# Windowed attention in blocks of 64 tokens: half-size score tiles in one layer of a twelve-layer decoder

### Which function is being tuned?

```python
def _L1_attn_ref(x, qkv_w, qkv_b, proj_w, proj_b, rel_bias):
    NUM_HEADS, WINDOW = 16, 64
    B, S, D = x.shape                      # 16, 128, 128
    H, W = (NUM_HEADS, WINDOW)
    hd, nW = D // H, S // W                # 8, 2
    scale = 1.0 / np.sqrt(hd)
    xw = x.reshape(B, nW, W, D)
    qkv = (xw @ qkv_w + qkv_b).reshape(B, nW, W, 3, H, hd)
    q, k, v = (qkv[..., 0, :, :], qkv[..., 1, :, :], qkv[..., 2, :, :])
    attn = jnp.einsum('bnqhd,bnkhd->bnhqk', q, k) * scale
    attn = attn + _rel_pos_bias(rel_bias, W)[None, None]
    attn = jax.nn.softmax(attn, axis=-1)
    out = jnp.einsum('bnhqk,bnkhd->bnqhd', attn, v).reshape(B, S, D)
    return out @ proj_w + proj_b
# x = _layernorm(x + _L1_attn_ref(x, ...))
```

### Which lines change?

In L1_attn each score tile holds only the 64 keys of the query's own window. Two score products of 64 queries x 256 columns (4 heads x 64 keys) go to the two halves of the partitions of a bank. The bias table is loaded without its -1e30 parts, into a tile of its own. Bias add, maximum, exponentials, multiplication, and the copies out of PSUM work on 256 columns of a unit instead of 512. One 128 x 128 transposition turns two heads, so a unit has two instead of four. The values are projected for each window onto both halves of the partitions, and the value products take 64 queries at a time. In `PT_ACT` the copies of units 0 and 1 of a step go from ScalarE to VectorE. Ahead of the first layer VectorE makes a small table with four copies.

```diff
-PT_ACT = {"h8": (3,), "h8p": (0, 1, 3), "h8r": (1, 2, 3)}
+PT_ACT = {"h8": (3,), "h8p": (3,), "h8r": (1, 2, 3)}
...
@@ load_first
+                elif layer.kind == "h8p":
+                    a, n = cols[layer.name]["relpos"]
+                    sp.dma_start(w[layer.name][:, :], dram[layer.name][:, 0:a]).then_inc(w_in[layer.name], 16)
+                    of = dram[layer.name][:, a:a + n].rearrange("p (h k) -> p h k", k=S)
+                    for half in range(2):
+                        rows = slice(WINDOW * half, WINDOW * half + WINDOW)
+                        sp.dma_start(near[rows, :, :], of[rows, :, rows]).then_inc(near_in, 16)
@@ make_tables
+            for half in range(2):
+                rows = slice(WINDOW * half, WINDOW * half + WINDOW)
+                for j in range(2):
+                    dve.tensor_copy(pair_pick[rows, j, :], value_pick[rows, 2 * j + half, :])
@@ run_loop
+                near = sb(tag + "near", [P, 16, WINDOW], scope=scope)
+                pair_pick = sb(tag + "pair_pick", [P, 2, D], scope=scope)
+            def wide(kind):
+                return 4 * WINDOW if kind == "h8p" else 512
@@ TensorE: project
+                        elif name == "v" and kind == "h8p":
+                            for at in range(2):
+                                for half in range(2):
+                                    mm = pe.matmul(bank[WINDOW * half:WINDOW * half + WINDOW, at * D:(at + 1) * D], XT[:, b, at * WINDOW:(at + 1) * WINDOW], W(s, "Wv"), start=True, stop=True)
@@ TensorE: scores
+                            if kind == "h8p":
+                                for m in two:
+                                    group = slice(32 * (i + m - n), 32 * (i + m - n) + 32)
+                                    for at in range(2):
+                                        near_rows = slice(WINDOW * at, WINDOW * at + WINDOW)
+                                        mm = pe.matmul(heads_view(bank_of("scores", m)[near_rows, 0:4 * WINDOW], 4), QK[group, plan.ring(s, 2), 0, near_rows],
+                                                       Kz[group, plan.ring(s, 2), :, near_rows], start=True, stop=True)
+                                    mm.then_inc(sems["scores_ready"], 1)
+                                return
@@ TensorE: second
-                            for j in range(4):
+                            for j in range(2 if kind == "h8p" else 4):
                                 mm = pe.transpose(bank[:, j * S:(j + 1) * S], Pb[:, n % PB, j * S:(j + 1) * S], ident)
@@ TensorE: values
+                        elif kind == "h8p":
+                            for at in range(2):
+                                keys = slice(at * WINDOW, (at + 1) * WINDOW)
+                                for p in range(2):
+                                    for j in range(4):
+                                        mm = pe.matmul(value_bank[32 * j:32 * j + 32, keys], Vm[:, plan.ring(s, 3), 2 * at + p, 32 * j:32 * j + 32],
+                                                       PT[:, (n - 3 + j) % PT_RING, p * S + at * WINDOW:p * S + (at + 1) * WINDOW], start=p == 0, stop=p == 1)
@@ ScalarE: front, turned
-                            heads, width = (2, 256) if kind == "h64m" else (4, S)
+                            heads, width = (2, 256) if kind == "h64m" else (4, WINDOW) if kind == "h8p" else (4, S)
...
-                            act.activation(PT[:, n % PT_RING, :], bank_of("second", n)[:, :], ACT.Copy).then_inc(sems["pt_act"], 1)
+                            act.activation(PT[:, n % PT_RING, 0:wide(kind)], bank_of("second", n)[:, 0:wide(kind)], ACT.Copy).then_inc(sems["pt_act"], 1)
@@ VectorE: take, front, back
+                        elif name == "v" and kind == "h8p":
+                            op = dve.tensor_tensor(Vm[:, plan.ring(s, 3), :, :].rearrange("p (a j) d -> p a j d", a=2),
+                                                   heads_view(bank[:, 0:2 * D], 2).unsqueeze(2).to_broadcast([P, 2, 2, D]),
+                                                   pair_pick[:, :, :].unsqueeze(1).to_broadcast([P, 2, 2, D]), ALU.mult)
...
-                                    add = W(s, "relpos").rearrange("p (e u k) -> p u e k", e=4, u=4)[:, i, :, :]
+                                    wait_once(dve, near_in, 32)
+                                    add = near[:, :, :].rearrange("p (e u) k -> p u e k", e=4)[:, i, :, :]
...
-                                dve.tensor_tensor(of, heads_view(bank[:, :], heads), add, ALU.add).then_inc(sems["moved"], 1)
+                                dve.tensor_tensor(of, heads_view(bank[:, 0:wide(kind)], heads), add, ALU.add).then_inc(sems["moved"], 1)
...
-                            dve.tensor_copy(PT[:, n % PT_RING, :], bank_of("second", n)[:, :]).then_inc(sems["pt_dve"], 1)
+                            dve.tensor_copy(PT[:, n % PT_RING, 0:wide(kind)], bank_of("second", n)[:, 0:wide(kind)]).then_inc(sems["pt_dve"], 1)
@@ GpSimd: probabilities
-                            p = heads_view(Pb[:, n % PB, :], heads)
-                            pool.tensor_tensor(p, p, along(rinv[:, n % PB, 0:heads], 512 // heads), ALU.mult).then_inc(sems["norm_done"], 1)
+                            p = heads_view(Pb[:, n % PB, 0:wide(kind)], heads)
+                            pool.tensor_tensor(p, p, along(rinv[:, n % PB, 0:heads], wide(kind) // heads), ALU.mult).then_inc(sems["norm_done"], 1)
```

More of the change, by code:

```diff
@@ L683, in load_given, with load_first @@
             sp.dma_start(to[:, :, :].rearrange("p a n -> p (a n)"), of).then_inc(given_in[name], 16)
+        near_in = sem("near_in")
         qkv_in, bias_in, table_in, tables_ready, ones_ready = (sem(n) for n in ("qkv_in", "bias_in", "table_in", "tables_ready", "ones_ready"))
-        def load_first(sp, w, given):
+        def load_first(sp, w, given, near):
             first = LOOP_A[0].name
@@ L716, in load_first, with make_tables @@
             sp.dma_start(kept["wq"][:, :, :].rearrange("p c d -> p (c d)"), dram["L2_ffn"]).then_inc(w_in["L2_ffn"], 16)
-        def make_tables(dve, w, qpe, kpe):
+        def make_tables(dve, w, qpe, kpe, pair_pick):
             pe_t = part(const, "const", "pe")
@@ L903, in _ @@
                     if not last_loop:
-                        load_first(sp, w, given)
+                        load_first(sp, w, given, near)
                     else:
@@ L1440, in front @@
                             if kind in STAGES["moved"]:
-                                of = heads_view(Pb[:, n % PB, :], heads)
+                                of = heads_view(Pb[:, n % PB, 0:wide(kind)], heads)
                                 if kind == "h8p":
-                                    add = W(s, "relpos").rearrange("p (e u k) -> p u e k", e=4, u=4)[:, i, :, :]
+                                    wait_once(dve, near_in, 32)
+                                    add = near[:, :, :].rearrange("p (e u) k -> p u e k", e=4)[:, i, :, :]
                                 else:
@@ L1572, in _ @@
                     else:
-                        make_tables(dve, w, qpe, kpe)
+                        make_tables(dve, w, qpe, kpe, pair_pick)
                     for n in plan.slots():
@@ L1707, in decoder_kernel @@
             for layer in LOOP_A:
-                w[layer.name] = sb("w_" + layer.name, [P, sum(n for _, n in cols[layer.name].values())], scope=scope)
+                n = cols[layer.name]["relpos"][0] if layer.kind == "h8p" else sum(n for _, n in cols[layer.name].values())
+                w[layer.name] = sb("w_" + layer.name, [P, n], scope=scope)
             given = {"ctxT": sb("ctx_t", [P, G, S], scope=scope), "mask_bk1": sb("mask_1", [P, G], U8, scope=scope)}
```

### Where does the old version spend its time?

One profiled execution on the slowest core, in us unless ns is written; L12 is line 12 of the kernel. 1 busy time (PEld: TensorE's weight loads), 2 busy tenths in 40 slices (PEclk: granted clock), 3 DMA queues, 4 the chain that ended last, 5 costly groups with the idle time before them and its releaser, 6 DMA issues. The chain is left out here.

```text
span 1871.7 us, 41569 instructions
## 1 busy us (share of the span) xinstructions
PE 1676.0 (90%) x14697; PEld 1230.0 (66%) x14697; DVE 1455.6 (78%) x3913; ACT 1246.9 (67%) x4817; POOL 767.0 (41%) x928
## 2 busy tenths in 40 slices
PE   8999999999888898789999999607988999999998
PEld 7886558889655565336678887305555677776667
DVE  6667886777888899898867777688998777777765
ACT  4447986665799999128974443544987666666765
POOL 2236870000466787017740000024775443444345
PEclk9999999999988999889999999859999999999999
DMA  8000000000000000000000000200000000000000
GB/s 301 1 1 1 2 2 2 1 2 2 1 1 2 2 2 2 1 1 2 2 2 2 2 2 2 108 0 1 2 2 1 1 1 1 1 2 1 1 1 24
DMA packets 9596, 22.78 MB, mean 12 GB/s; under 512 B 3120, under 2 KB 6448, under 8 KB 8624
## 3 DMA queue, kind: packets, MB, share of 16 engines
q1 hardware_dynamic: 9392, 20.13, 3.1%
HBM read 19.08 MB, written 1.05 MB: 11 GB/s over the span
## 5 line engine op out<-in xcount | busy, mean ns | idle before, releaser
L1648 POOL TENSOR_TENSOR a_probs<-a_probs,a_rinv 128x512 f32<-128x512 f32 x288 | 299.6, 1042 | 181.0 <-DVE a_rinv L1481 177.7
L1276 ACT ACTIVATE a_probs<-bank,a_negmax 128x128 f32<-128x128 f32 x896 | 326.2, 439 | 18.7 <-DVE a_negmax L1450 18.6
L1648 POOL TENSOR_TENSOR c_probs<-c_probs,c_rinv 128x512 f32<-128x512 f32 x192 | 200.4, 1044 | 209.1 <-DVE c_rinv L1481 206.0
L1684 POOL TENSOR_TENSOR a_rstd<-a_ve,neg_half 128x1 f32<-128x1 f32 x128 | 70.4, 550 | 516.2 <-DVE a_ve L1539 515.5
L1276 ACT ACTIVATION_READ_ACCUMULATOR a_probs<-bank,a_negmax 128x1 f32 x896 | 240.5, 280 | 0.0
L1081 PEld LDWEIGHTS bank<-const,a_probs 128*128 128x128 f32 x1152 | 133.1, 146 | 124.1 <-issue 106.0
L1081 PE MATMUL bank<-const,a_probs 128*128 128x128 f32 x1152 | 191.2, 291 | 1.8 <-DVE a_probs_t L1488 0.9
L1450 DVE TENSOR_REDUCE a_negmax<-bank 128x4 f32<-128x512 f32 x224 | 151.8, 679 | 20.4 <-PE bank L1052 16.6
L1052 PE MATMUL bank<-a_kz,a_qk 32*128 32x512 f32 x512 | 148.1, 655 | 1.9 <-DVE a_probs L1448 1.6
L1063 PE MATMUL bank<-state_t,w_L_ffn 128*128 128x128 f32 x1024 | 136.1, 276 | 0.0
L1488 DVE COPY a_probs_t<-bank 128x512 f32<-128x512 f32 x160 | 109.3, 683 | 24.8 <-PE bank L1081 24.8
(11 more groups left out here) (261 smaller groups left out, 4408.9 us busy)
## 6 DMA issues: line engine op xcount, KB each, us to landing
w_L_ffn<-in_L_ffn SPq DMA_DIRECT2D x1, 3184.0 KB, 19.7
w_L_xattn<-in_L_xattn SPq DMA_DIRECT2D x1, 2050.0 KB, 8.5
w_L_attn<-in_L_attn SPq DMA_DIRECT2D x3, 512.0 KB, 5.7
w_L_xattn<-in_L_xattn SPq DMA_DIRECT2D x1, 1536.0 KB, 25.9
w_L_attn<-in_L_attn SPq DMA_DIRECT2D x1, 1345.5 KB, 22.5
ctx_t<-in_ctxT SPq DMA_DIRECT2D x1, 1024.0 KB, 12.3
ctx<-in_ctx SPq DMA_DIRECT2D x1, 1024.0 KB, 11.7
out<-state SPq DMA_DIRECT2D x16, 64.0 KB, 1.6
```

What stands on the lines that cost most here:

```text
L1276: op = act.activation(p, bank_of("scores", n)[:, j * width:(j + 1) * width], ACT.Exp, bias=negmax[:, n % PB, j:j + 1], accum_out=rsum[:, n ...
L1648: pool.tensor_tensor(p, p, along(rinv[:, n % PB, 0:heads], 512 // heads), ALU.mult).then_inc(sems["norm_done"], 1)
L1684: pool.tensor_tensor(rstd[:, b:b + 1], ve[:, b:b + 1], neg_half[:, 0:1], ALU.pow).then_inc(sems["rstd_ready"], 1)
```

### What were the times without the change?

| | |
|---|---|
| median of 3 runs | 1878.05 us (1877.23 to 1878.54) |
| the profiled execution: its time, its span | 1873.52 us, 1871.7 us |
| busy share of the span: TensorE, VectorE, ScalarE, GpSimd | 90%, 78%, 67%, 41% |
| first and last bias add of L1_attn (L1448, 64 of them) | 487.5 and 623.8 us |
| mean granted TensorE clock of the run | 0.962 |

### What was predicted before the run?

ScalarE was taken to bound the fourth layer's stretch: 16 x 2.0 = 32 us saved, less 4 us for waits and 0.5 us for the start copies, leaving 28 us. Forecast 1850 us, range 1843 to 1860.

### Did it help?

Faster: a run takes 1.7% less time than it did.

| | before | after |
|---|---|---|
| median | 1877.64 us (4 runs, 1875.95 to 1878.54) | 1846.77 us (4 runs, 1843.18 to 1850.62) |
| ratio after / before | | 0.9832, 95% interval 0.9814 to 0.9849 |
| the profiled execution: its time, its span | 1873.52 us, 1871.7 us | 1848.42 us, 1846.6 us |
| first and last bias add of L1_attn | 487.5 and 623.8 us: 136.3 us | 490.0 and 594.7 us: 104.7 us |
| mean granted TensorE clock of the run | 0.962 | 0.952 |

The kernel is 30.9 us faster (1.7%). It holds 63 of the 64 units' intervals, so a sample takes 104.7 / 63 x 4 = 6.65 us, against 8.65 us before.

A forecast was written before the change was run, and what follows sets the result against it.

The forecast's parts named there:

- ScalarE bounds the stage, so its loss is the stage's gain: Fourth layer's stretch: ScalarE, busy 63.04 of 65 us, sets the pace; its loss is the gain until VectorE takes over.
- The work taken off ScalarE is 2.0 us a sample, so a sample goes from 8.65 to about 6.6 us: ScalarE in the fourth layer: narrower exponentials 0.85, two copies gone 0.96, remaining copy 0.21, together 2.0 us a sample.
- the narrower exponentials: ScalarE, fourth layer: sixteen exponentials of 64 columns instead of 128 save 0.85 us a sample.
- The two copies moved to VectorE: ScalarE, fourth layer: two 512-wide copies leave for VectorE, saving 2 x 0.48 = 0.96 us a sample.
- the half width of the one that stays: ScalarE, fourth layer: the remaining copy is 256 wide, saving 0.21 us a sample.
- VectorE close behind, at 6.2 us: VectorE, fourth layer: from 7.6 us a sample, less 2.3, plus two copies of about 0.42, to about 6.2 us.
- 4 us given back by waits between ScalarE and VectorE: Fourth layer: both engines within 7% in a fixed order of work; waits take 0.25 us a sample, 4 us.
- TensorE should not bound, as it has half the transposes: TensorE, fourth layer: half the transposes and shorter value products, so it should not bound; no size given.
- The four small copies for the new table, ahead of the first layer, cost 0.5 us: Start of the kernel: four small copies before the first scores may cost 0.5 us.
- The strongest way to the other side: Fourth layer: VectorE's three copies wait 1.0 us each for transposes; 9.2 us a sample, 1887 us; chance of slower 0.02.

### Why was the prediction right, and which of its terms were not?

The main cause of the measured 30.9 us: ScalarE sets the pace of the stretch of L1_attn (from its first to its last bias add), and the change takes 30.0 us of busy time off it (131.83 to 101.83 us). The stretch went from 136.3 to 104.7 us.

**ScalarE bounds the stage, so its loss is the stage's gain: right.** It is 97% busy in the stretch before and after. Adding work to ScalarE lengthens the stretch: exponentials over 128 columns instead of 64 cost 11.4 us, at 12.1 us more busy time, and the two 256-wide copies put back on it cost 12.0 us, although VectorE was relieved of them; 7.9 us of that are busy time, the rest mostly waits for TensorE's transpositions. Adding work to TensorE alone did not lengthen the stretch: 101.1 and 101.2 us with two kinds of extra work, against 104.7 and 104.5 without.

**The work taken off ScalarE is 2.0 us a sample, so a sample goes from 8.65 to about 6.6 us: right.** Measured 6.65 us. By terms over 16 samples: the narrower exponentials were put at 13.6 us and undoing them measured 11.4. The two copies moved to VectorE were put at 15.4 us, at their full width of 512 columns, and the half width of the one that stays at 3.4 us. Moving the two back at half width measured 12.0 us, and the narrower width of all three copies is 3 x 0.21 x 16 = 10.1 us, an estimate from the copy's 595 ns before and 382 ns after. The two runs and this estimate add up to 33.5 us against the 31.6 of the stretch; the runs with the work put back also ran TensorE at a lower clock, 0.76, which may be the surplus; that was not tested.

The Trainium skill ("ScalarE: Activation LUTs", section "What ACT_TABLE_LOAD costs") gives about 280 ns plus 0.833 ns a column for an activation with a bias read from memory: as an estimate 333 ns for 64 columns and 387 for 128. The trace has 349 and 406 ns, 5% higher, and 0.89 ns a column between them. It agrees on what matters here: halving the columns leaves most of the instruction.

**VectorE close behind, at 6.2 us: right.** It is busy 95.50 of 105 us, 6.05 us a sample. The two parts of the change need each other: the copies moved alone, at full width, brought nothing (ratio 0.9993), because VectorE then filled 97% of the stretch.

**4 us given back by waits between ScalarE and VectorE: mis-sized, as nothing was given back.** After the change ScalarE waited 0.4 us for VectorE in the stretch, and its idle time of all kinds fell, from 4.2 to 3.2 us.

**TensorE should not bound, as it has half the transposes: right that it does not bound, but less work on TensorE was not free.** With the four transpositions a unit of before put back the stretch was 101.1 us, 3.6 us shorter than with two. What the stretch still loses to TensorE comes from its clock: its granted mean in the stretch is 0.90 before and 0.81 after, and 0.98 with either extra transpositions or unrelated filler products, whose results nobody reads. Of its two levels, 1.2 and 2.4 GHz, a mean of 0.81 means the lower one for about 38% of the time, 0.98 for about 4%. At the lower clock products end later, ScalarE waits for projections and value products, and the stretch is 3.3 to 3.6 us longer. The kernel before, at 0.90, may lose some of that too: no run added TensorE work to it, so how much of the loss is due to the change is open. The Trainium skill ("TensorE: Matmul & The Clock Gate", section "Part 1: The HAM clock gate") says that this clock follows how busy TensorE has been of late. The runs with more TensorE work agree with it, 0.98 against 0.80 to 0.81.

**The four small copies for the new table, ahead of the first layer, cost 0.5 us: mis-sized.** They delay VectorE by 0.7 us, and the first exponential came 2.2 us later (16.01 against 13.84 us). The delay itself is the smaller part; the larger is that the TensorE products behind it took longer. It is not a fixed price: in six traces of kernels with these copies, which differ only in code that is not reached before 16 us, the first 16 products took 3.61 to 3.78 us five times and 2.05 us once, with the first exponential between 13.99 and 16.23 us. Two traces without the copies have 3.09 and 2.77 us. That the copies cause the longer products is not shown.

**The strongest way to the other side**, VectorE's copies blocking its queue while they wait for transpositions, for 1.0 us each, did not come about: from 500 to 590 us VectorE's 40 copies waited 0.8 us in all.

In sum: 31.6 us in the stretch where 32.4 were reckoned and 4 taken off again for waits, 2.2 us lost at the start where 0.5 were. The two misses, 3.2 and 1.7 us, are of opposite sign, so part of the closeness of the forecast, 1850 us against 1846.77, is luck. They leave 29.4 of the 30.9 us between the medians; the last 1.5 us are not accounted for. The profiled execution of after, whose span is only 25.1 us shorter, also lost time in later stages that the change does not touch; in a second trace of the same kernel the span was 1841.0 us with nearly the same stretch (104.5 us) and the same start (25.7 us for the first output of the first layer in both), so that part is the scatter of single executions.

### What carries over to other kernels?

Find the engine that is busy in the stage, and price a change by what that engine loses; when a change shrinks tiles, count instructions first, since halving the columns of a small activation took only 13% off its pace (0.38 to 0.33 us). Move work to the neighbour together with what makes room there: the move alone was worth nothing here, within the change 12 us of the stretch. And look at the granted TensorE clock of the stage after a change that relieves TensorE: if it fell and the pace-setting engine waits for products now and then, useless TensorE work may be worth more than it costs (with the filler products 7.4 us between medians here, of which the traces show 3.3 us in the stretch).

### What did the runs show of the hardware that was not expected?

- More TensorE work made the stage shorter: 128 more fp32 transpositions (two a unit), or 128 more bf16 products of 256 columns, each raised the granted clock in the stretch from 0.80 or 0.81 to 0.98, and TensorE's busy time fell from 92.76 us to 88.03 and 88.53 us.
- When the half-width kernel was made slower (exponentials over 128 columns, or the two copies back on ScalarE), the granted clock of TensorE in the stretch fell further, to 0.76.
- At the start of the program the same 16 fp32 products took between 2.05 and 3.78 us in eight traces. The windows view gives a granted clock of 1.00 from 8 to 16 us in all of them, so these records do not name the cause. What sets it is open, and leaving the small copies out of the start was not tried.
